# Folding the router into the projection, and normalising on ScalarE, in the front of a four-stage kernel

**Trace summary.** The page is one execution under the profiler, slowest core; times in us unless marked ns, Lnnn a source line. Parts: engine busy times, 40 slices in busy tenths (PEclk is TensorE's granted clock), DMA queues, the critical chain, the costliest instruction groups (busy, mean ns, idle before and its releaser), DMA issues.

```text
span 717.3 us, 12622 instructions
## 1 busy us (share of the span) xinstructions
PE 642.5 (90%) x4736; PEld 514.0 (72%) x4736; DVE 441.1 (61%) x871; ACT 355.1 (50%) x1036; POOL 421.7 (59%) x362
## 2 busy tenths in 40 slices
PE   3982599999859999999589999999999999999886
PEld 1661287778659999999256776777777777767675
DVE  0357255333223333332499899889889889999853
ACT  2111022332223333322166877787877787867663
POOL 0120744220067300000699999999999999999955
PEclk9975699999989999999699999999999999999999
DMA  8510233445427755650000000000000000000001
GB/s 265 238 52 8 44 97 89 118 107 172 191 62 260 232 191 176 186 169 1 1 1 1 1 1 2 1 2 1 1 2 1 1 2 1 8 5 10 5 8 30
DMA packets 22812, 49.13 MB, mean 69 GB/s; under 512 B 3552, under 2 KB 14176, under 8 KB 22496
## 3 DMA queue, kind: packets, MB, share of 16 engines
q1 hardware_dynamic: 11808, 39.20, 16.3%
q0 software_dynamic: 2304, 4.72, 3.1%
q10 hardware_dynamic: 8640, 4.41, 2.2%
HBM read 43.61 MB, written 4.72 MB: 67 GB/s over the span
## 4 chain that ended last, share of the span: by engine, by line
PE 31%; ACT 11%; DVE 9%; issue 1%; DVEq 0%
PE bank L951 7%; ACT pa L1071 6%; PE bank L1032 4%; PE bank L983 4%; PE bank L1051 4%; PE bank L1001 3%; DVE pa L1141 3%; PE bank L1010 3%; ACT L1071 2%; PE bank L963 2%; PE bank L1027 2%; ACT pT L1087 1%; PE bank L1062 1%; DVE ag L1165 1%; DVE ss L1179 1%
## 5 line engine op out<-in xcount | busy, mean ns | idle before, releaser
L1242 POOL TENSOR_TENSOR raw<-t 128x1024 f32<-128x1024 f32 x32 | 76.4, 2388 | 106.4 <-DVE t L1136 106.4
L1248 POOL TENSOR_TENSOR rn<-ssm,nhalf 128x16 f32<-128x16 f32 x32 | 102.0, 3188 | 2.7
L1071 ACT ACTIVATE pa<-bank,nb 128x128 f32<-128x128 f32 x256 | 90.2, 383 | 1.2 <-DVE nb L1145 1.1
L356 PE MATMUL bank<-x_all,w 128*128 128x384 f32 (+1 forms) x256 | 78.9, 443 | 0.5 <-DVE h L690 0.4
L503 POOL DMA_INDIRECT xs<-xnbuf,source x40 | 40.1, 1003 | 66.0 <-PE bank L345 31.1
L463 ACT ACTIVATE x_all<-bank 128x384 f32<-128x384 f32 (+1 forms) x64 | 28.0, 438 | 96.1 <-PE bank L356 93.2
L983 PE MATMUL bank<-wqkv,cT 128*128 128x512 f32 x128 | 64.4, 627 | 8.6 <-DVE t L1136 7.8
L690 DVE TENSOR_TENSOR h<-x_all,bank 128x384 f32<-128x384 f32 (+1 forms) x64 | 31.2, 488 | 64.6 <-ACT x_all L463 64.4
L1141 DVE TENSOR_TENSOR pa<-pa,rl 128x512 f32<-128x512 f32 x64 | 63.6, 994 | 2.2
L743 POOL DMA_INDIRECT gy<-ybuf,gidx x32 | 31.8, 995 | 55.7 <-POOLq L233 46.2
L840 PE MATMUL bank<-x1Ts,wsel 128*128 128x128 f32 x512 | 63.9, 279 | 0.4 <-issue 0.4
(11 more groups left out here) (169 smaller groups left out, 1462.4 us busy)
## 6 DMA issues: line engine op xcount, KB each, us to landing
wsel<-in_wskill SPq DMA_DIRECT2D x32, 768.0 KB, 4.6
w<-in_w SPq DMA_DIRECT2D x8, 512.0 KB, 4.9
w<-in_w SPq DMA_DIRECT2D x8, 256.0 KB, 3.2
wqkv<-in_wqkv SPq DMA_DIRECT2D x1, 1536.0 KB, 14.3
ybuf<-ctok ACTq DMA_DIRECT2D x8, 192.0 KB, 3.7
h<-in_xT SPq DMA_DIRECT2D x4, 256.0 KB, 8.0
ctok<-in_xtok SPq DMA_DIRECT2D x1, 1024.0 KB, 10.6
xnbuf<-xn ACTq DMA_DIRECT2D x4, 256.0 KB, 2.2
```

Source lines behind the costliest of these rows:

```text
L356: ins = nc.tensor.matmul(bank[:, 2 * (u % 2) + j, 0:HALF[k]], w12[:, p, j * FF + f * 128:j * FF + (f + 1) * 128], xsT[:, p, starts[k]:star ...
L1071: ins = nc.scalar.activation(pa[:, k % 2, par, b, :], bank[:, SB[par], b * S:(b + 1) * S], ACT.Exp, bias=nb[:, k % 2, h:h + 1], accum_out= ...
L1242: nc.gpsimd.tensor_tensor(raw[:, k % 2, :], t1[:, k % 2, :], t2[:, k % 2, :], ALU.add).then_inc(add_sb, 1)
L1248: nc.gpsimd.tensor_tensor(rn[:, k % 3, :], ssm[:], g["nhalf"][:].to_broadcast([128, 16]), ALU.pow).then_inc(rn_sb, 1)
```

**Starting point.**

| | us |
|---|---|
| median of 3 runs (718.85 to 727.69) | 719.1 |
| the profiled execution | 719.08 |
| its span in the trace | 717.3 |

**Task.**

```python
# stage 1: projection, normalisation, router, experts
out = einsum('btc,oc->bto', x, W_base) + b_base
h = einsum('btc,erc->bter', x, As)
c = out + einsum('bter,eor,be->bto', h, Bs, w) * 2.0
xn = (c - mu) / sqrt(var + 1e-05) * ln_gamma + ln_beta
logits = clip(xn @ Wr.T, -10000, 10000)
ex = exp(logits - logits.max(-1, keepdims=True))
probs = ex / (ex.sum(-1, keepdims=True) + 1e-12)
top_p, top_i = top_k(probs, 2)
# rank of each pick within its expert, stable in token order; kept if rank < 640
buf[e, rank] = xn[token]
g, u = split(einsum('ecd,efd->ecf', buf, W12))
y = einsum('ecf,edf->ecd', silu(g) * u, W3)
x = x + sum over both picks of y[e, rank] * top_p * kept
# stage 2: per sequence two chosen experts and a shared one (gelu, tanh form), then
# stage 3: two layers of windowed attention and a gated feed-forward part (gelu)
```

**Modification.**

- Router folded: `(gamma * WrT)`, centred over the features, is multiplied with the projection's matrices on the chip, so that eight more columns of each projection product hold the logits up to the factor rstd; the turning, copying and product of the router are gone.
- The bias is added by VectorE as it copies the projection to SBUF, not by a product with a row of ones.
- ScalarE normalises from SBUF with `rstd` and `nmr` (minus mean times rstd, two more GpSimd operations); `gamma` and `beta` are applied where the gathered tokens are copied after their transposes. The stores to `xnbuf` are issued from the SyncE queue.
- The first pick is read from the logits, the second from the exponentials; the probabilities are worked out later, among the experts.
- The first expert's first products stand ahead of the second half's transposes.
- Activation tables are loaded by hand at fixed places.

```diff
+                for i in range(NG):
+                    sp.wait_ge(xn_done, i + 1)
+                    sp.dma_start(xnbuf.rearrange("(t p) d -> p t d", p=128)[:, i * G:(i + 1) * G, :],
+                                 xn[:, i * G:(i + 1) * G, :]).then_inc(xn_out, 16)
...
                 def project(i):
 
+                    if i >= 2:
+                        pe.wait_ge(c0_sb, i - 1)
+                    place = lambda t: bank[:, 2 + 2 * (i % 2) + t // 2, (t % 2) * (D + E):(t % 2 + 1) * (D + E)]
+                    for t in range(G):
+                        nc.tensor.matmul(place(t), xT[:, i * G * S + t * S:i * G * S + (t + 1) * S], WBT[:, 0, :],
+                                         start=(t % 2 == 0), stop=False)
                     pe.wait_ge(hs_sb, i + 1)
-                    if i >= 2:
-                        pe.wait_ge(xg_done, i - 1)
                     for t in range(G):
-                        o = bank[:, 2 + i % 2, t * D:(t + 1) * D]
-                        nc.tensor.matmul(o, xT[:, i * G * S + t * S:i * G * S + (t + 1) * S], WbT[:],
-                                         start=True, stop=False)
-                        nc.tensor.matmul(o, one[:], rows[0:1, 0, :], start=False, stop=False)
-                        last = nc.tensor.matmul(o, hs[:, i % 2, t * S:(t + 1) * S], BsT[:], start=False, stop=True)
+                        last = nc.tensor.matmul(place(t), hs[:, i % 2, t * S:(t + 1) * S], WBT[:, 1, :],
+                                                start=False, stop=(t % 2 == 1))
                     last.then_inc(c0_ps, 1)
-
-                def router(i):
-
-                    pe.wait_ge(xn_done, i + 1)
-                    if i >= 2:
-                        pe.wait_ge(xnT_sb, i - 1)
-                    for t in range(G):
...
+                pe.wait_ge(ones_set, 2)
+                pe.wait_ge(gWr_sb, 1)
+                nc.tensor.matmul(bank[:, FOLD, 0:E], ones32[:], gWr[:], start=True, stop=True).then_inc(sum_ps, 1)
+                pe.wait_ge(gWc_sb, 1)
+                nc.tensor.matmul(bank[:, FOLD, E:2 * E], Wb, gWc[:], start=True, stop=True)
+                nc.tensor.matmul(bank[:, FOLD, 2 * E:3 * E], Bs, gWc[:], start=True, stop=True)
+                pe.wait_ge(gWc_sb, 2)
+                nc.tensor.matmul(bank[:, FOLD, 3 * E:5 * E], ones32[:], shifts[:].rearrange("p k e -> p (k e)"),
+                                 start=True, stop=True).then_inc(fold_ps, 1)
+                pe.wait_ge(lora_in, 32)
                 lora(0)
                 lora(1)
-                pe.wait_ge(first, 48)
-                pe.wait_ge(small, 3)
+                pe.wait_ge(proj_in, 16)
+                pe.wait_ge(fold_sb, 1)
                 for i in range(NG):
                     project(i)
                     if i + 2 < NG:
...
-                    router(i)
-
-
...
 
-                def transpose_x(e):
+                def transpose_half(e, k):
...
-                        if c in (nchunk[0] - 1, NCH - 1):
-                            ins.then_inc(xsT_ps, 1)
+                        pe.wait_ge(xsT_sb, 2 * (e - 1) + k + 1)
+                    pe.wait_ge(x_in[p][k], 16 * nchunk[k] * (e // 2 + 1))
+                    for c in range(nchunk[k]):
+                        ins = nc.tensor.transpose(bank[:, 4 + k, c * 128:(c + 1) * 128],
+                                                  xs[:, p, starts[k] // 128 + c, :], g["eye"][:])
...
-                transpose_x(0)
+                transpose_half(0, 0)
...
                         if f < nchunk[1] and e >= 1:
                             down(e - 1, 1, f)
+                        if f == 1 and e == 0:
+                            transpose_half(0, 1)
...
                         gate_up(e, 1, f)
                         if f == 0 and e < E - 1:
-                            transpose_x(e + 1)
+                            transpose_half(e + 1, 0)
+                            transpose_half(e + 1, 1)
                         if f < nchunk[0]:
                             down(e, 0, f)
...
+                nc.scalar.preload_act_table_set(EXP_SET)
                 act.wait_ge(wc_done, 1)
+
+                def normalise(i):
+
+                    act.wait_ge(nmr_done, 3 * (i + 1))
+                    for t in range(G):
+                        last = nc.scalar.activation(xn[:, i * G + t, :], c0[:, i % 2, t, 0:D], ACT.Identity,
+                                                    scale=rstd[:, i % 2, t:t + 1], bias=nmr[:, i % 2, t:t + 1])
+                    last.then_inc(xn_done, 1)
+
                 scale_h(0)
                 scale_h(1)
-                act.wait_ge(router_in, 32)
+                scale_h(2)
+                normalise(0)
+                scale_h(3)
                 act.wait_ge(table_in, 64)
-                nc.scalar.copy(before[:], masks[:, 1, :]).then_inc(small, 1)
-                scale_h(2)
-                nc.scalar.copy(iota[:], masks[:, 2, :]).then_inc(small, 1)
-                scale_h(3)
+                nc.scalar.copy(before[:], masks[:, 1, :]).then_inc(before_sb, 1)
+                normalise(1)
+                nc.scalar.copy(iota[:], masks[:, 2, :]).then_inc(iota_sb, 1)
+                act.wait_ge(lgc_ready, 1)
+                nc.scalar.activation(exc[:], lgc[:], ACT.Exp).then_inc(exc_ready, 1)
+                normalise(2)
+                act.wait_ge(lg_ready, 1)
+                nc.scalar.activation(ex[:], lg[:], ACT.Exp).then_inc(ex_ready, 1)
+                normalise(3)
+                act.wait_ge(eye_in, 16)
                 nc.scalar.copy(g["eye16"][:], g["eye"][:])
                 nc.scalar.copy(g["mask"][:], masks[:, 0, :])
-                for i in range(NG):
-                    act.wait_ge(xnT_ps, i + 1)
-                    if i >= 2:
-                        act.wait_ge(lg_ps, i - 1)
-                    nc.scalar.copy(xnT[:, i % 2, :], bank[:, 4 + i % 2, :]).then_inc(xnT_sb, 1)
-                    act.dma_start(xnbuf.rearrange("(t p) d -> p t d", p=128)[:, i * G:(i + 1) * G, :],
-                                  xn[:, i * G:(i + 1) * G, :]).then_inc(xn_out, 16)
-                act.wait_ge(lgc_ready, 1)
-                nc.scalar.activation(exc[:], lgc[:], ACT.Exp).then_inc(exc_ready, 1)
-                act.wait_ge(lg_ready, 1)
-                nc.scalar.activation(ex[:], lg[:], ACT.Exp).then_inc(ex_ready, 1)
                 act.wait_ge(ohr_done, 1)
                 nc.scalar.copy(flat_be(ranks[:]), bank[:, RANKS, 0:B * E]).then_inc(ranks_sb, 1)
+                nc.scalar.preload_act_table_set(SILU_SET)
 
                 def store(e, k):
...
+                    pool.wait_ge(rstd_done, i + 1)
+                    nc.gpsimd.tensor_tensor(nmr[:, i % 2, :], mv[:, i % 2, :, 0], rstd[:, i % 2, :],
+                                            ALU.mult).then_inc(nmr_done, 2)
+                    pool.wait_ge(nmr_done, 3 * i + 2)
+                    nc.gpsimd.tensor_scalar(nmr[:, i % 2, :], nmr[:, i % 2, :], -1.0, None,
+                                            ALU.mult).then_inc(nmr_done, 1)
...
+                dve.wait_ge(fold_in, 16)
+                nc.vector.tensor_scalar(gWr[:], WrT, vecs[:, 1:2], None, ALU.mult).then_inc(gWr_sb, 1)
                 dve.wait_ge(lora_in, 32)
                 nc.vector.tensor_scalar_mul(wcol2[:], wcol[:], LORA_SCALE).then_inc(wc_done, 1)
-                dve.wait_ge(first, 48)
+                dve.wait_ge(sum_ps, 1)
+                nc.vector.scalar_tensor_tensor(out=gWc[:], in0=bank[:, FOLD, 0:E], scalar=-1.0 / D, in1=gWr[:],
+                                               op0=ALU.mult, op1=ALU.add).then_inc(gWc_sb, 1)
+                dve.wait_ge(gWc_sb, 1)
+                nc.vector.tensor_scalar(shifts[:, 0, :], gWc[:], vecs[:, 0:1], None, ALU.mult)
+                nc.vector.tensor_scalar(shifts[:, 1, :], WrT, vecs[:, 2:3], None, ALU.mult).then_inc(gWc_sb, 1)
+                dve.wait_ge(fold_ps, 1)
+                folded = bank[:, FOLD, E:5 * E].rearrange("p (k e) -> p k e", e=E)
+                nc.vector.tensor_copy(WBT[:, :, D:D + E], folded[:, 0:2, :]).then_inc(fold_sb, 1)
+                nc.vector.tensor_copy(added[:], folded[:, 2:4, :])
+                then(nc.vector.tensor_copy(bias[:, D:D + E], folded[:, 2, :]))
+                dve.wait_ge(proj_in, 32)
...
                 def statistics(i):
 
                     dve.wait_ge(c0_ps, i + 1)
-                    c0 = bank[:, 2 + i % 2, :].rearrange("p (t d) -> p t d", t=G)
+                    if i >= 2:
+                        dve.wait_ge(xn_done, i - 1)
+                        dve.wait_ge(lgs_sb, i - 1)
+                    ps = bank[:, 2 + 2 * (i % 2):4 + 2 * (i % 2), 0:2 * (D + E)].rearrange("p w (t d) -> p w t d", t=2)
+                    nc.vector.tensor_tensor(c0[:, i % 2].rearrange("p (w t) d -> p w t d", t=2), ps,
+                                            bias[:].unsqueeze(1).unsqueeze(1).to_broadcast([128, 2, 2, D + E]),
```

(170 more changed lines are left out.)

11 lines of the change are left out of this document (6 added, 5 removed).

**Outcome.** Run time went down by 3.7%.

The kernel after takes 690.65 us (median of 4, 690.47 to 691.46), the kernel before 718.98 us (median of 4, 715.13 to 727.69): ratio 0.9625, 95% interval 0.9587 to 0.9664, so 28.3 us less. The profiled execution took 690.54 us, its span is 688.7 us, against 719.08 and 717.3 before.

A forecast was written before the change was run, and what follows sets the result against it. The prediction took the first 82 us, a serial front, as what the change acts on; gains of 8.5 + 8.6 + 2.2 + 2.4 = 21.7 us, with perhaps 1 us for added table loads, gave 698 us, range 692 to 704.

The forecast's parts named there:

- the front: The first 82 us, serial, one engine after another ending the wait; a microsecond removed should reach the end unless handed back.
- Start of the projection: First projection product, at 14.90 us behind a cast, would wait only until 12.1 us for folded weights and low-rank product: 2.8 us.
- The projection itself: 32 products of 136 columns replace 48 at 0.49 us each; end taken as 34 us, 8.5 us earlier including the start.
- From the last product to the logits: From 42.50 to 55.98 us, 13.5 us would become 4.9 (copy, statistics, rstd, scaling and small operations): gain 8.6 us.
- Choice of the experts: Choice of two experts, 55.98 to 61.36 us: ten operations at 0.32 us replace sixteen and the exponential, gain 2.2 us.
- the first expert: Its products waited for the second half until 82.03 us, though the first was copied at 79.53: gain 2.4 us.
- Ranks, slots and gathers: Stages of the front said to stay as they were, with no gain counted.
- Table loads: Hand-placed loads replace 30 automatic ones of 1.28 us; four or so added near the drain, for perhaps 1 us.
- The feared return of 41 us: Strongest way to end slower: 16 load pairs ahead of waits delay copies TensorE needs, 16 x 2.57 us, time 739 us.

**Why the prediction was right in direction and 7 us short.**

The prediction said 698 us with a range of 692 to 704; measured were 690.65 us, 7.3 under the point and just below the range. The main cause of the outcome is the front, which reached the first expert product 32.0 us earlier (82.03 and 50.06 us), and in it the projection: it ended at 22.83 instead of 42.50 us. The largest single part of that is the one-row bias product. Taking it alone out of the kernel before gave 704.0 us, 15.0 of the 28.3 us, and ended the projection at 26.9 us. The other parts of the change were not tried one by one; what they gave is read from the timeline.

- **Start of the projection, forecast 2.8 us earlier.** It was 3.0 (11.88 instead of 14.90 us). The folding was over before the second low-rank product, as said.
- **The projection itself: the step that failed.** It took one mean price, "(27.6 - 4.2) / 48 = 0.49 us per product", carried it over to 32 products and had the projection end at 34 us. By that mean the sixteen bias products are worth 7.8 us; with them gone the projection of the kernel before ended 15.6 us earlier. The 0.49 us mixes one-row products with full ones, and both clock levels. At full pace a full product took 0.22 us and the one-row product added 0.61; at half pace 0.43 and 1.0. And full pace came at 13.4 us in the kernel after, at 34.4 in the kernel before. With a one-row product for each tile put back into the kernel after, it took 709.09 us (703.91 in the traced execution), half pace lasted until 23 us and the projection ended at 36.9; with the added products at all 128 rows it took 693.65 us at full pace from the second tile on, and ended at 25.7. So it is the single row, not the number of products.
- **The clock changed within the stretch, and the column of the granted clock does not show it.** It reads 1.00 from 14.8 to 42 us of the kernel before, but the same 512-column product takes 1.91 us at 22.5 us there and 1.02 in the kernel after; the lengths show half pace (1.2 of 2.4 GHz). The trace's records of the clock begin with the rise to full pace, at 34.4 us before and 13.4 after, and ahead of its first record the profile reads 1.00. The Trainium skill's page "TensorE: Matmul & The Clock Gate" (Part 1: The HAM clock gate) says that the half rate is the default and that activity releases it. The run without the one-row products agrees, at full pace by 20.2 us from a start at 15.1. The kernel before does not: TensorE was busy without a break from 14.90 us and stayed at half pace until 34.4; there the measurement decides. Why it rose just then, and why a one-row product costs more and goes with the lower clock, no run here shows.
- **From the last product to the logits, forecast 8.6 us gained.** 8.0 were: 5.5 us are left and not 4.9, because VectorE's biased copy of the last group started at 23.41 us, 0.6 after its product, waiting for ScalarE to normalise out of the same of two buffers.
- **Choice of the experts, forecast 2.2, and the first expert, forecast 2.4.** They gave 2.05 and 2.3 us (the row of the first copy, over at 79.53 us, leaves 2.5 to gain, and that copy, which now also scales and shifts, took 0.68 us instead of 0.56). Ranks, slots and gathers stayed, as said.
- **Table loads, forecast 1 us lost near the drain.** No cost of the four more loads (34 for 30) shows there: from the start of the last query, key and value product to the end pass 54.9 us, 55.7 before. But 3.4 of the 32.0 us went back, nearly all of it in the transformer. GpSimd's power took 104.6 us in all instead of 102.0, and its sum 77.2 instead of 76.4, together 3.4 us on an engine with hardly a gap. With the tables loaded where they were, the same kernel's profiled execution had 102.0 and 76.4 us and a span of 685.8 instead of 688.7 us; its times (687.53 to 691.49) overlap with those of the kernel after. The feared return of 41 us, by loads that hold back copies TensorE waits for, did not appear: all that was lost behind the front is the 3.4 us.
- **Two engines, one after the other.** That loss was no term of the forecast. The power took 3.40 us behind a division of VectorE that started 0.1 us ahead, and 2.93 where it started first; two steps took 22.16 us with the early loads and 21.68 with the late ones, the 0.47 us of one power. The division took 2.40 us when it started inside GpSimd's sum and ended 0.55 us after it, and 0.69 outside the sum. The Trainium skill's page "SBUF — State Buffer" (SBUF: two separate sides) says that VectorE, with two inputs in SBUF, and GpSimd take a shared pair of ports as an exclusive lock, first come first served and for the whole instruction. The traces agree for the division behind the sum and for the power behind the division. They do not for the division behind the power: started 0.16 us after it, it still took 0.69 us.

The misses partly cancel, which is luck and not the forecast's doing: the projection was 11.2 us better than forecast, 3.4 went back later where 1 was expected, the logits fell 0.6 short, and the choice of the experts and the first expert together 0.3.

**What to carry to other kernels.**

A product with one row in the array can cost nearly three times a full one (0.61 and 0.22 us here) and go with half pace for as long as 19 us; add a bias on another engine, or see what the neighbours' pace is with it gone. Do not price a stretch by its mean: take the start-to-start distance of each form at each pace, and read the pace from the length of a known product where the clock column shows no change. And a load moved off one engine's path moves the order in which two others meet; look for the engine without gaps first.

**What had not been expected of the hardware.**

A one-row float32 product (1 x 128 weights) between full ones added 0.61 us at full pace and 1.0 at half, a full-height one took 0.22 and 0.43. With one in each tile TensorE stayed at half pace through 19 us of unbroken work (14.90 to 34.4 us); with full products alone it was at full pace 5 us after the same start (15.1 and 20.2 us).
